# Strassen kernel on Trainium2: two spare PSUM banks for the first pair, two products exchanged, and three pieces of work moved in their queues

## The edit

Five places are touched. The square sum s2 of the third and fourth 512 tokens stands ahead of chunk 4 instead of chunk 3. In the first pair of each group, P2 stands ahead of P3. The first pair of all (i = 0) has P1, P6, P7 and P4 in bank 6, P2 in bank 1, and P5 and P3 in bank 7; before, these were banks 0, 1 and 2. Of pair 20, the weight sums S1 and S2 on VectorE stand at the end of double pairs 3 and 4 instead of 2 and 3. On GpSimd, sum S4 of the second layer-2 pair of each group waits until the last batch of T4 is done.

```diff
@@ wo_order
-            if t + 1 < NT and c == (3 if t else 4):
+            if t + 1 < NT and c == 4:
                 yield "s2", t + 1, 0
@@ pe_order
         for i in range(i0, i0 + NP - 1):
-            yield "P3", i
-            yield "P2", i
+            if i == i0:
+                yield "P2", i
+                yield "P3", i
+            else:
+                yield "P3", i
+                yield "P2", i
             yield "P6", i
@@ bank_uses
+        elif i == 0:
+            use((what, i), {0: 6, 1: 1, 2: 7}[BANK_OF[what]])
         else:
             use((what, i), BANK_OF[what] + 3 * (i % 2))
@@ dve_prog
                     if n == 1:
                         code(i0)
-                    if n == 2:
+                    if n == 3:
                         weight_sums(i0, (0,))
-                    if n == 3:
+                    if n == 4:
                         weight_sums(i0, (1,))
@@ pool_prog
             for i in range(i0, i0 + NP):
+                if i == i0 + 16:
+                    e.wait_ge(r_t4, sums_at[gr, 1, 12])
                 if i < i0 + NP - 1:
                     weight_sum("S4", i + 1)
```

## The program it belongs to

```python
xn = layernorm(x)
# attention part, on layernorm(x):
key, value, query = xn @ Wk + bk, xn @ Wv + bv, xn @ Wq + bq
key_phase   = tanh(key @ Wkp + bkp) * phase_scale
query_phase = tanh(query @ Wqp + bqp) * phase_scale
mem_real = cumsum(value * cos(key_phase), within chunks of 64 tokens)
mem_imag = cumsum(value * sin(key_phase), within chunks of 64 tokens)
r = (mem_real * cos(query_phase) + mem_imag * sin(query_phase)) / sqrt(1024)
attn = xn + layernorm(r) @ Wo + bo
# feed-forward part, three layers with weights of +1 and -1:
h = relu(s0 * concat([xn, -xn]) @ W0) * 2      # W0 is 2048 x 4096
h = relu(s1 * h @ W1) * 2                      # W1 is 4096 x 4096
ffn = s2 * h @ W2                              # W2 is 4096 x 1024
out = x + attn + ffn
```

## The kernel as it stood

| | us |
|---|---|
| median of 3 runs | 1531.1 (1531.05 to 1532.07) |
| the profiled execution | 1530.77 |
| its span on the slowest core | 1529.2 (all cores 1526.1 to 1529.2) |
| TensorE matmuls (PE) busy | 1489.9 (97%) |
| VectorE (DVE) busy | 1001.9 (66%) |
| ScalarE (ACT) busy | 510.0 (33%) |
| GpSimd (POOL) busy | 474.4 (31%) |

### Profiler output for the unedited kernel

The page is one execution under the profiler, slowest core; times in us unless marked ns, Lnnn a source line. Parts: engine busy times, 40 slices in busy tenths (PEclk is TensorE's granted clock), DMA queues, the critical chain, the costliest instruction groups (busy, mean ns, idle before and its releaser), DMA issues.

```text
span 1529.2 us, 20412 instructions; the slowest of 8 cores (1526.1 to 1529.2 us)
## 1 busy us (share of the span) xinstructions
PE 1489.9 (97%) x7120; PEld 678.3 (44%) x7120; DVE 1001.9 (66%) x831; ACT 510.0 (33%) x635; POOL 474.4 (31%) x269
## 2 busy tenths in 40 slices
PE   6979999999999999999999999999999999999998
PEld 2444444444434444444444444444444444444444
DVE  1369987899895655657565755775566575655753
ACT  0168987788741212112121002562121121211000
POOL 6011211110592423324243332443233332423331
PEclk9989999999999999999999999999999999999999
DMA  9973446331252121212216873101211122113962
GB/s 128 204 177 56 64 64 112 56 56 29 95 168 66 58 69 49 66 48 69 72 46 170 233 176 113 42 15 59 73 49 66 49 70 68 51 69 99 270 165 83
DMA packets 68756, 140.38 MB, mean 92 GB/s; under 512 B 7088, under 2 KB 39216, under 8 KB 67760
## 3 DMA queue, kind: packets, MB, share of 16 engines
q1 hardware_dynamic: 45312, 99.21, 20.6%
q0 software_dynamic: 20896, 31.47, 14.3%
q10 hardware_dynamic: 2448, 8.39, 1.4%
HBM read 120.96 MB, written 32.77 MB: 101 GB/s over the span
## 4 chain that ended last, share of the span: by engine, by line
PE 89%; DMA 3%; DVE 3%; issue 2%; POOL 2%; ACT 1%; DVEq 0%; SPq 0%; ACTq 0%; POOLq 0%
PE ps L604 63%; PE ps L528 7%; PE ps L477 7%; PE ps L630 5%; PE ps L539 4%; DMA wqp_sb<-w_qp 2%; PE ps L552 2%; DVE t_sb L1135 1%; PE ps L489 1%; DMA xt<-x_tm 1%; DVE po L1061 0%; ACT rsq L726 0%; POOL wkT_sb L1346 0%; POOL wkp_sb L1347 0%; PE ps L434 0%
## 5 line engine op out<-in xcount | busy, mean ns | idle before, releaser
L1384 POOL TENSOR_TENSOR ws<-wg,ws 128x2048 fp8e4<-128x2048 fp8e4 x39 | 151.3, 3880 | 482.4 <-DVE ws L1088 482.4
L604 PE MATMUL ps<-t_sb,ws 128*128 128x512 f16 x1280 | 289.8, 379 | 2.3 <-DVE t_sb L1135 2.2
L1153 DVE TENSOR_TENSOR X<-ps,X 128x512 f32<-128x512 f32 x96 | 65.7, 685 | 290.4 <-PE ps L604 290.4
L604 PE MATMUL ps<-h1a_sb,wg 128*128 128x512 f16 x1024 | 232.8, 381 | 3.7 <-DVE po L1061 3.7
L604 PEld LDWEIGHTS ps<-t_sb,ws 128*128 128x128 fp8e4 x1280 | 125.0, 98 | 154.0 <-issue 3.7
L1379 POOL TENSOR_TENSOR ws<-wg 128x2048 fp8e4<-128x2048 fp8e4 x40 | 153.3, 3832 | 83.5 <-DVE wg L1067 54.1
L604 PEld LDWEIGHTS ps<-h1a_sb,wg 128*128 128x128 fp8e4 x1024 | 100.5, 98 | 126.2 <-issue 6.8
L604 PE MATMUL ps<-h1b_sb,ws 128*128 128x512 f16 x640 | 144.7, 379 | 1.8 <-ACT X L802 1.8
L604 PE MATMUL ps<-t_sb,w 128*128 128x512 f16 x640 | 144.7, 379 | 0.0
L604 PE MATMUL ps<-h1b_sb,wg 128*128 128x512 f16 x640 | 144.7, 379 | 0.0
L1067 DVE TENSOR_SCALAR wg<-wg 128x1536 int32<-128x1536 int32 x40 | 136.5, 3412 | 2.6 <-DMA wg<-k12t 2.5
(11 more groups left out here) (142 smaller groups left out, 1762.2 us busy)
## 6 DMA issues: line engine op xcount, KB each, us to landing
wg<-k12t SPq DMA_DIRECT2D x40, 768.0 KB, 4.5
w<-k12t SPq DMA_DIRECT2D x40, 256.0 KB, 4.7
xt<-x_tm SPq DMA_DIRECT2D x16, 512.0 KB, 10.6
acc_d<-ob SPq DMA_DIRECT2D x16, 512.0 KB, 3.4
accb<-acc_d SPq DMA_DIRECT2D x16, 512.0 KB, 5.3
accb<-x_fm POOLq DMA_DIRECT2D x16, 512.0 KB, 6.9
h_d<-st_c SPq DMA_DIRECT2D x60, 128.0 KB, 1.7
out_fm<-accb ACTq DMA_DIRECT2D x15, 512.0 KB, 5.0
```

Of the source, the lines that this page charges most:

```text
L604: mm = e.matmul(ps, lhsT=w[:, kc, :], rhs=operand(nm, i, kc), start=(kc == 0 and nm in ("P1", "P2", "P5")), stop=(kc == 15), skip_group_ch ...
L1153: e.tensor_tensor(x[:], bank(key), x[:], op=ALU.add).then_inc(drained[U[key][1]], 1)
L1384: e.tensor_tensor(ws[g][:, 2, :], a12, ws[g][:, 0, :], op=ALU.subtract, saturate=False).then_inc(r_s34, 1)
```

## Timing with the edit

The kernel needs nearly the same time, 0.19% less.

The changed kernel took 1527.77 us (median of 18 runs) against 1530.87 us of the kernel before in 18 runs beside it: a ratio of 0.9981 with a 95% interval of 0.9974 to 0.9989, or 2.9 us (1.7 to 4.0) less. All ratios here, but not the medians, leave out runs in which one die of the chip ran at a lower clock. The profiled execution took 1527.88 us, with a span of 1526.3 us on its slowest core, core 7 (before: 1529.2 us on core 3). Lines of the helpers stand six further down: L604 of before is L610.

What follows compares the result with a forecast made beforehand. TensorE, busy 97% of the span, was taken as the bound, so only its gaps could be won: 3.7 + 1.8 + 1.5 + 1.4 + 1.4 - 2.4 = 7.4 us, 1531.1 to 1523.7 us, 8 times in 10 between 1521.2 and 1526.8.

Steps and rivals of the forecast that it cites:

- the bank, order and square-sum parts: First pair and square sums: waits of 3.7 us for po, 1.8 for P5's copy and 1.5 for the squares all go.
- S4 then ends about 0.4 us after P3 of the next pair could start, so 2.2 becomes about 0.8: Start of layer 2: with S4 behind T4, two waits of 1.1 us go but P3 waits briefly for S4; 1.4 us won.
- the 1.4 us: Start of layer 2: gain from S4 behind T4, as TensorE's waits for T3 fall from 2.2 to about 0.8 us.
- the later sums: Double pairs: S1 and S2 later remove the 1.4 us wait for z_x, but a new wait of 2.4 us comes.
- the way to a slower kernel: Moved S4 sums block VectorE or hold P3 for 3.8 us at three places: 12 us back, 1534 us; chance of slower 0.02.
- a new wait of 2.4 us: Double pair 5: S4 shifts into its middle, blocks VectorE and delays adds that free P4's bank; 2.4 us (1.8 to 3).
- the prediction's own argument for the double pairs: Double pair 5: GpSimd's S4 of 3.83 us in its middle blocks VectorE, so adds freeing P4's bank come late; 2.4 us lost.

## Afterwards

### Why the prediction was wrong

The prediction was 1523.7 us (1521.2 to 1526.8), 7.4 less than before; 2.9 less was measured. The direction was right, the size not.

**The main cause** is that both moves around GpSimd's 3.8 us sum S4 put it where it holds up a VectorE operation with an add behind it that TensorE needs at once. With the bank, order and square-sum parts alone the kernel took 0.65% (10 us) less than before. Making S4 of the second layer-2 pair wait for T4 took 4.3 us of that again (the changed kernel without this wait had a ratio of 0.9953 instead of 0.9981), and VectorE's later sums for pair 20 in the double pairs, which push GpSimd's S4 of that pair back, took 2.8 (0.9963 with them put back). 10 less 7.1 is the 2.9 measured.

**The step that failed: "S4 then ends about 0.4 us after P3 of the next pair could start, so 2.2 becomes about 0.8".** S4 did end there: with VectorE's decode of the next weights moved behind the add of P5 the wait was 0.57 us, and for S4. But P3 has a second thing to wait for, its bank. P5's add, which empties it, stood in VectorE's queue behind a decode that takes 0.95 us by itself, and S4, started 0.3 us earlier, stretched that decode to 4.33. The prediction had priced S4's effect on VectorE at its old place and only its end at the new one. The two waits were 2.27 us each, 4.5 in all; instead of 1.4 won this part cost 4.3. That the exchange of decode and add alone brought the kernel to 1522.03 us, a ratio of 0.9954, with S4 left behind T4, shows that the queue and not S4's end was the cause.

**The second miss: the 1.4 us were not there to be won.** The wait of 2.2 us for T3, from which they come, was that of the slowest core. Six others waited 0.8 to 1.7 us there, and core 1 not at all, but 2.4 us for adds, since S4's old start hung on when a DMA had landed. With the wait for T4 and the add ahead of the decode the ratio was 0.9954, without the wait for T4 it was 0.9953: even well placed, the later S4 gained nothing that can be measured. Core 1 also shows that the kernel before had a case to read the failed step from: there S4 ran beside T4, and P3 waited 0.96 us for the add.

**The third: the clock was left out of the sum, on both sides.** Behind the old wait of 3.7 us the first 32 matmuls took 8.75 us instead of 7.07, with a granted clock of 0.62 in the 4.5 us behind it. So the new banks were worth 5.4 us by the trace, not 3.7; alone they brought 5.2 (ratio 0.9966), with an interval of 3.2 to 7.2. The changed kernel gave that back: behind the 2.56 us gap of the double pairs 16 matmuls took 1.7 us longer on the slowest core (P4 3.13 instead of 1.89 us, the eight behind it 2.38), and behind the second group's 2.27 us gap P3 took 5.16 instead of 3.62; five of eight cores had each of these. The Trainium skill, TensorE: Matmul & The Clock Gate, section "What's actually happening", says that the idle and the busy state run at 1.2 and 2.4 GHz; these traces agree, with 427 ns between the slow matmuls and 216 between the fast. Why the same gap dropped the clock on some cores and not on others, no run here shows.

**By parts**, the bank, order and square-sum parts were forecast at 7.0 us won and brought 10.0 (7.2 to 12.7); the wait for T4 was forecast at 1.4 won and lost 4.3; the later sums were forecast at 1.0 lost (1.4 won less 2.4) and lost 2.8. So two misses of 5.7 and 1.8 us are partly hidden by one of 3.0 the other way, which was luck: 1.7 of it is the clock, and the rest is open, since the order and the square sums were never changed alone and the interval holds it. The sum of the way to a slower kernel has a slip too: 12 us back against 9.8 won is 1533.3 us, not 1534.

**What held.** The double pairs: a new wait of 2.4 us was forecast for GpSimd's S4 in the middle of double pair 5, and 2.56 was measured; the mechanism is shown, as with only S4 moved one double pair on, the wait vanished on all cores and the kernel took 0.39% less than before. Only the clock behind it (1.7 us) was missing. The waits for the scaling of a projection chunk (po), for the copy of P5 and for the squares went, as forecast, and no later work of VectorE took them back.

The Trainium skill, SBUF — State Buffer, section "Who interferes with whom", says of VectorE's two-port modes that whichever of VectorE and GpSimd issues first gets the shared pair for the whole instruction and the other fully blocks, that a VectorE operation with two inputs in SBUF contends with a GpSimd one that reads SBUF, and that one with at most one such input, outside these modes, does not. The traces agree: decode 4.33 us for 0.95, the subtraction T1 4.32 for 0.68, while the adds out of PSUM kept their 0.75 us beside a running S4. By that rule the prediction's own argument for the double pairs should have been made for layer 2 as well.

### What to carry to other kernels

When a long GpSimd operation is moved, write down what VectorE has in its queue during the operation's new 4 us, up to the first entry that TensorE waits for; the operation's own end is only one of the things that can be late. Place it where one of the adds out of PSUM that kept their 0.75 us here, or idle time, comes next, or put the urgent add ahead of the one that will be blocked: here exchanging two entries of VectorE's queue brought 4 us. And read a long gap of TensorE together with the matmuls behind it, since their slow start belongs to its price.

### What the runs showed that was not expected

Gaps of TensorE of one length did not have one price. In the three profiled executions that had the 2.27 us gaps, the half clock followed the one in the second group on 11 of 24 cores and the one in the first group on none of 24 (1.00 from 866.8 to 870.3 us on core 7 of the changed kernel). The 2.56 us gap of the double pairs, in three executions as well, was followed by it on 16 of 24, and gaps of 1.4 us on none. Where it followed, it cost 1.5 to 1.7 us. So a gap of 2.27 us cost 2.3 or about 3.9 us, and since the slowest of eight cores counts, one core in eight that has the higher price can set the time.

The kernel before lost 5.4 us at the turn from the projection to the first Strassen pair, 1.7 of it in rows that count as busy. A busy share of 97% did not show that.
